# Reordering TensorE and VectorE work in the odd slots of an AdaLN state-space and channel-mix block

### What does this kernel compute?

```python
h = layernorm(x) * (1 + ca) + sa                       # "LN1"; sa, ca, ga, sb, cb, gb come from silu(c) @ wmod
omega = clip(softplus(h @ W_omega.T + b_omega), 1e-4, 100)
zeta  = sigmoid(h @ W_zeta.T + b_zeta)
A, S, d, F = omega**2, 1 / (1 + DT*DT*A), 1 - zeta, h @ W_B.T + b_B
def step(z, y):                                        # along the 2048 rows
    return d*(S*z - DT*A*S*y) + F[:M], d*(DT*S*z + S*y) + F[M:]
x = x + ga * (xs @ C.T + h @ D_mat.T)                  # xs are the states z, y
h = layernorm(x) * (1 + cb) + sb                       # "LN2"
xr = mu_r * h + (1 - mu_r) * previous_row(h)           # xk alike with mu_k
r  = sigmoid(xr @ W_r.T)
out = x + gb * (r * (relu(xk @ W_k.T)**2 @ W_v.T))
```

### Which lines change?

In the odd slot TensorE now makes the D and state products of unit u + 2 right behind LN2's transposes, then the first two transposed blocks of chunk q + 3, r, the other two blocks, and v. ScalarE squares relu ahead of the h blocks, and takes LN2's statistics earlier. VectorE's `output` is cut in two: `read_out` (the reading of ps_tv) and `gated_out` (gate and add). `read_out` of the even unit moves from the beginning of the odd slot into the end of the even slot, ahead of normalise2; the residual in the even slot is no longer interleaved with recurrence steps, the odd slot's extra six steps are gone, and h_low is done in two halves.

```diff
--- before.py
+++ after.py
@@ -465,17 +465,17 @@
                         pe.wait_ge(s_xs_lo, q + 2)
                         states_part(u + 2, ps_cd)
                 else:
-                    if q + 3 < NCHUNK:
-                        pe.wait_ge(s_xn1, q * TPC + 4 * TPC)
-                        pe.wait_ge(s_pev, q + 3)
-                        t1_blocks(q + 3, (0, 1))
                     if u + 2 < NUNIT:
                         pe.wait_ge(s_gated, u * TPU + 2 * TPU)
                         h_part(u + 2, ps_cd)
                         states_part(u + 2, ps_cd)
                     if q + 3 < NCHUNK:
+                        pe.wait_ge(s_xn1, q * TPC + 4 * TPC)
+                        pe.wait_ge(s_pev, q + 3)
+                        t1_blocks(q + 3, (0, 1))
+                    r_product(u)
+                    if q + 3 < NCHUNK:
                         rest_transposed_in(q + 3)
-                    r_product(u)
                 v_product(u)
 
 
@@ -721,20 +721,19 @@
                         squares1(q + 3)
                         normalise1(q + 3)
                 else:
-                    if next_t1:
-                        h_blocks(q + 3, (0, 1))
                     relu_squared(u)
-                    if next_t1:
-                        h_high(q + 3, (0, 1))
                     if next_mix:
                         mix_high(u + 1, 0)
                     if next_t1:
+                        h_blocks(q + 3, (0, 1))
+                        h_high(q + 3, (0, 1))
+                    if next_cd:
+                        statistics2(u + 2)
+                    if next_mix:
+                        mix_high(u + 1, 1)
+                    if next_t1:
                         h_blocks(q + 3, (2, 3))
                         h_high(q + 3, (2, 3))
-                    if next_mix:
-                        mix_high(u + 1, 1)
-                    if next_cd:
-                        statistics2(u + 2)
                     tanh(u)
 
 
@@ -841,16 +840,19 @@
                                       ALU.add, ALU.mult).then_inc(s_xn2, 1)
                     yield
 
-            def output(u):
-
-                if u % UPB == 0:
-                    dve.wait_ge(s_gate_b, u // UPB * 16 + 16)
+            def read_out(u):
+
                 for i in range(TPU):
                     dve.wait_ge(s_v, u * TPU + i + 1)
                     dve.wait_ge(s_rt, u * TPU + TPU + i + 1)
                     dve.scalar_tensor_tensor(rt[:, i, :], rt[:, i, :], 1.0, ps_tv[:, i, :], ALU.add, ALU.mult)\
                        .then_inc(s_rv, 1)
                     yield
+
+            def gated_out(u):
+
+                if u % UPB == 0:
+                    dve.wait_ge(s_gate_b, u // UPB * 16 + 16)
                 for i in range(TPU):
                     dve.wait_ge(s_rv, u * TPU + TPU + i + 1)
                     dve.tensor_tensor(rt[:, i, :], rt[:, i, :], gate_b[:, :], ALU.mult).then_inc(s_rvg, 1)
@@ -1143,9 +1145,10 @@
                 next_mix, next_cd, next_t1 = u + 1 < NUNIT, u + 2 < NUNIT, q + 3 < NCHUNK
                 if s + 1 == UPB and next_mix:
                     new_columns(b + 1, tab_m, cur_m, s_cur_m)
-                if u:
-                    beside(rec, output(u - 1), 2)
                 if u % 2 == 0:
+                    if u:
+                        beside(rec, read_out(u - 1), 2)
+                        beside(rec, gated_out(u - 1), 2)
                     if next_mix:
                         beside(rec, mixes(u + 1), 1)
                     beside(rec, k_low(u), 2)
@@ -1160,13 +1163,15 @@
                         run(mix_low(u + 1, 1))
                     take(rec, 2)
                     if next_cd:
-                        beside(rec, residual(u + 2), 1)
-                        take(rec, 4)
+                        run(residual(u + 2))
+                        take(rec, 3)
+                    beside(rec, read_out(u), 2)
+                    if next_cd:
                         beside(rec, normalise2(u + 2), 1)
                 else:
                     if s // 2 + 3 == CPB and next_t1:
                         new_columns(b + 1, tab_h, cur_h, s_cur_h)
-                    take(rec, 6)
+                    beside(rec, gated_out(u - 1), 2)
                     if next_mix:
                         beside(rec, mixes(u + 1), 1)
                     if next_cd:
@@ -1175,12 +1180,15 @@
                     if next_mix:
                         run(mix_low(u + 1, 0))
                     if next_t1:
-                        beside(rec, h_low(q + 3, range(KC)), 1)
+                        beside(rec, h_low(q + 3, (0, 1)), 1)
                     if next_mix:
                         run(mix_low(u + 1, 1))
                     if next_cd:
                         beside(rec, normalise2(u + 2), 1)
-            run(output(NUNIT - 1))
+                    if next_t1:
+                        beside(rec, h_low(q + 3, (2, 3)), 1)
+            run(read_out(NUNIT - 1))
+            run(gated_out(NUNIT - 1))
 
 
         @block.gpsimd
```

### What did one profiled run look like?

One profiled execution on the slowest core, in us unless ns is written; L12 is line 12 of the kernel. 1 busy time (PEld: TensorE's weight loads), 2 busy tenths in 40 slices (PEclk: granted clock), 3 DMA queues, 4 the chain that ended last, 5 costly groups with the idle time before them and its releaser, 6 DMA issues.

```text
span 1079.2 us, 14772 instructions
## 1 busy us (share of the span) xinstructions
PE 972.1 (90%) x4992; PEld 806.7 (75%) x4992; DVE 790.1 (73%) x2137; ACT 765.8 (71%) x1599; POOL 83.6 (8%) x123
## 2 busy tenths in 40 slices
PE   4856979899898989989898998989899898999997
PEld 1335768788687878868787886878788787887886
DVE  1477787695868868596886958688685967869663
ACT  6768867768777776877677687777768776764551
POOL 1350010100100010010100001010100101001000
PEclk9978989999899999999899998999999998999999
DMA  7551012020211202121120212112021211102001
GB/s 255 207 156 48 12 44 75 13 78 27 79 49 46 82 15 65 40 78 41 39 88 1 79 50 79 39 40 78 1 78 49 79 49 40 40 5 67 28 20 39
DMA packets 35259, 64.77 MB, mean 60 GB/s; under 512 B 3688, under 2 KB 4328, under 8 KB 35184
## 3 DMA queue, kind: packets, MB, share of 16 engines
q1 hardware_dynamic: 35184, 63.84, 17.6%
HBM read 47.02 MB, written 16.81 MB: 59 GB/s over the span
## 4 chain that ended last, share of the span: by engine, by line
PE 50%; ACT 28%; DVE 13%; issue 5%; DMA 2%; POOL 1%; SPq 1%; DVEq 0%; ACTq 0%
PE ps_kr L302 20%; PE ps_cd L302 12%; PE ps_tv L302 10%; ACT mix_full L596 5%; PE ps_pt L310 4%; ACT x_in L487 3%; ACT x_in L514 3%; DVE ee L892 2%; DVE mix_full L813 2%; ACT L561 2%; PE ps_pt L302 2%; PE ps_tv L344 2%; DVE x L832 1%; DVE rt L851 1%; ACT square_out L497 1%
## 5 line engine op out<-in xcount | busy, mean ns | idle before, releaser
L813 DVE SCALAR_TENSOR_TENSOR mix_full<-ps_tv,cur_m,mix_full 128x256 f32<-128x256 f32 x256 | 114.0, 477 | 15.4 <-ACT mix_full L596 15.3
L596 ACT ACTIVATE mix_full<-ps_tv,cur_m 128x255 f32<-128x255 f32 x256 | 119.6, 573 | 0.2 <-PE ps_tv L344 0.2
L615 ACT ACTIVATE kk<-ps_kr 128x512 f32<-128x512 f32 x64 | 36.4, 589 | 108.4 <-PE ps_kr L302 108.4
L1192 POOL TENSOR_SCALAR var<-sq 128x2 f32<-128x2 f32 (+1 forms) x48 | 16.4, 341 | 926.1 <-ACT square_out L497 926.1
L310 PE MATMUL ps_pt<-ident,x_in 128*128 128x128 f32 x256 | 46.8, 342 | 44.0 <-ACT x_in L514 36.1
L302 PE MATMUL ps_kr<-mix_k_hi,wk_hi 128*128 128x256 f32 x512 | 82.0, 282 | 0.2 <-issue 0.2
L302 PE MATMUL ps_kr<-mix_k_hi,wk_lo 128*128 128x256 f32 x512 | 81.4, 280 | 0.0
L302 PE MATMUL ps_kr<-mix_k_lo,wk_hi 128*128 128x256 f32 x512 | 81.4, 280 | 0.0
L302 PE MATMUL ps_cd<-wd_hi,h_hi 128*128 128x512 f32 x248 | 78.8, 445 | 0.0
L310 PEld LDWEIGHTS ps_pt<-ident,x_in 128*128 128x128 f32 x256 | 38.4, 177 | 50.8 <-ACT x_in L514 38.9
L302 PEld LDWEIGHTS ps_kr<-mix_k_hi,wk_hi 128*128 128x128 f32 x512 | 71.0, 189 | 4.7 <-issue 3.0
(11 more groups left out here) (172 smaller groups left out, 2395.8 us busy)
## 6 DMA issues: line engine op xcount, KB each, us to landing
x_in<-in_x SPq DMA_DIRECT2D x16, 1024.0 KB, 5.2
x<-in_x SPq DMA_DIRECT2D x32, 512.0 KB, 3.6
out<-x SPq DMA_DIRECT2D x32, 512.0 KB, 2.7
x<-in_wmod SPq DMA_DIRECT2D x4, 1024.0 KB, 6.5
mix_full<-in_wmod SPq DMA_DIRECT2D x2, 1024.0 KB, 7.4
x<-in_wd SPq DMA_DIRECT2D x1, 1024.0 KB, 4.9
x<-in_wr SPq DMA_DIRECT2D x1, 1024.0 KB, 7.4
x<-in_wv SPq DMA_DIRECT2D x1, 1024.0 KB, 5.5
```

Source lines behind the costliest of these rows:

```text
L596: mm = act.activation(mix[n][:, k, 1:UNIT], ps_tv[:, j, c * UNIT:(c + 1) * UNIT - 1], ACT.Identity, bias=cur_m[:, SHIFT + k:SHIFT + k + 1] ...
L615: act.activation(kk[:, i, :], ps_kr[:, i, :], ACT.Relu).then_inc(s_relu, 1)
L813: dve.scalar_tensor_tensor(mix[n][:, k, :], ps_tv[:, j, c * UNIT:(c + 1) * UNIT], cur_m[:, alpha + k:alpha + k + 1], mix[n][:, k, :], ALU. ...
L1192: pool.tensor_scalar(var[:, :], sq[:, :], 1.0 / D, EPS, ALU.mult, ALU.add).then_inc(s_var, 1)
```

### How long did it take before?

| | |
|---|---|
| median of 3 runs | 1082.84 us (1081.98 to 1085.07) |
| time of the profiled execution | 1081.86 us |
| its span | 1079.2 us |
| TensorE matmuls busy (PE) | 972.1 us, 90% |
| VectorE busy (DVE) | 790.1 us, 73% |
| ScalarE busy (ACT) | 765.8 us, 71% |
| GpSimd busy (POOL) | 83.6 us, 8% |
| mean granted TensorE clock | 0.954 of full speed |

### What happened to the run time?

Faster: a run takes 6.9% less time than it did.

The kernel after the change takes 1008.08 us (median of 4 runs, 1007.41 to 1009.5) against 1082.91 us before (median of 4, 1081.98 to 1085.07): a ratio of 0.9308, 95% interval 0.9291 to 0.9326. It is 74.8 us faster, more than was forecast.

A forecast was written before the change was run, and what follows sets the result against it. The prediction took TensorE to bound the kernel: 1083 us, less 69 us (33.0 + 16.1 us of stops, 20 us of low clock), plus 14 us for a new wait, gave 1028 us, range 1010 to 1052 us.

The forecast's parts named there:

- it stops twice in the odd slot: TensorE in the odd slot waits for x_in, 33.0 us in 12 waits, and for the ps_tv reading, 16.1 us in 12.
- the failed step: TensorE's odd slots: both stops and the slow clock behind them are worth at most 33.0 + 16.1 + 20 = 69 us.
- The low clock: Behind the odd slot's stops, transposes lose 0.93 and D matmuls 0.77 us: 1.7 us a chunk, some 20 us in 12.
- A new wait of about 1 us a chunk: Allowed for TensorE, which would reach v some 5.5 us earlier: 12 to 15 us in all with the clock.
- The strongest case against a gain: Even slot: recurrence steps delay mixes and ScalarE's projections, TensorE stops over 6 us a chunk, 1090 us; chance of slower 0.04.
- the ceiling: The most the change could gain in TensorE's odd slots: 33.0 + 16.1 + 20 = 69 us, down to 1014 us.
- the allowance: Time added back for a new TensorE wait of about 1 us a chunk with the clock: 14 us in the sum.

### Why was the forecast right in its mechanism and too small in its size?

The gain, 1082.9 to 1008.1 us, comes from two stops of TensorE in each chunk's odd slot, and from the low clock behind them. The sum, from the profiles of both kernels: 54.8 us of stops gone, 972.1 - 945.0 = 27.1 us of busy time gone, 7.2 us of waits come anew (2.3 us ahead of v, 2.6 us for tanh, 2.3 us for xs_lo), so 54.8 + 27.1 - 7.2 = 74.7 us, where 74.8 us were measured. That the stops are the cause is shown by runs: with one wait for x_in put back ahead of the D and state products, and nothing else altered, the changed kernel took 1041.8 us, 33.8 us more; and with VectorE's old list put back, by which the transposes of LN2 stopped again, it took 1041.0 us, 32.9 us more.

1. TensorE is the bound, and it stops twice in the odd slot, once for x_in and once for the reading of ps_tv; both stops go: right. The new order of TensorE's list removed the stop for x_in (35.8 us in 13 waits; in one odd slot x_in was now ready 5.1 us ahead of its transposes), the earlier reading of ps_tv removed the stop of LN2's transposes (19.0 us in 13 waits). With VectorE's old list in the changed kernel, the second came back alone (18.8 us in 13 waits), with other waits ahead of v, and the time was 1041.0 us.

2. The two stops and the clock are worth at most 69 us: mis-sized, and the failed step; they were worth 54.8 + 27.1 = 81.9 us. The stops, 5.7 us of the difference, were counted over 12 chunks, 49.1 us, from a view that began at 150 us. The first chunk's lay ahead of it:

```profile
144.74 1.09 PE L344 MATMUL ps_tv<-ident,xn 128*128 128x128 f32 x8 [2.90 <-DVE rt L851]
148.69 1.97 PE L310 MATMUL ps_pt<-ident,x_in 128*128 128x128 f32 x8 [2.86 <-ACT x_in L514]
```

The page of the kernel before has the whole: its transposes of x_in had waited 36.1 us. For 13 chunks it is 54.8 us.

3. The low clock costs 1.7 us a chunk, 20 us: mis-sized, the other 7 us of the failed step. It was read from one odd slot, and from the two rows next to the stop. For that slot the reading was right, but it is one of the six cheaper ones of 13. The windows of 10.02 us from the transposes on, four consecutive chunks of the kernel before (stretch, its length, PE busy and count, granted clock, DMA share, GB/s):

```profile
464.98:475.00 10.02, 10.02 (x47) 0.86 0.33 105
527.65:537.67 10.02, 10.02 (x38) 0.75 0.29 105
590.95:600.97 10.02, 10.02 (x44) 0.84 0.32 105
653.78:663.80 10.02, 10.02 (x37) 0.74 0.28 105
```

The engine is busy throughout, yet 0.14 to 0.16 of the clock is missing in one half of the chunks, 1.4 to 1.6 us, and 0.25 to 0.26 in the other, 2.5 to 2.6 us. The forecast had looked at the chunk of 590.95 us. In the dearer half the loss runs into a second group of matmuls:

```profile
527.65 1.97 PE L310 MATMUL ps_pt<-ident,x_in 128*128 128x128 f32 x8 [2.86 <-ACT x_in L514]
529.27 2.06 PE L302 MATMUL ps_cd<-wd_hi,h_hi 128*128 128x512 f32 x4
531.12 1.79 PE L302 MATMUL ps_cd<-wd_lo,h_hi 128*128 128x512 f32 x4
532.75 1.09 PE L302 MATMUL ps_cd<-wd_hi,h_lo 128*128 128x512 f32 x4
```

At full clock such a group takes 1.09 us; here two of them take 2.06 and 1.79 us. Over all chunks TensorE's busy time fell by 27.1 us, 2.1 us a chunk, and the clock missing in such windows behind all 13 stops adds up to 26.8 us. Not all of the 27.1 us need be the clock: the changed kernel with VectorE's old list, with a clock of 1.00 from 200 to 1000 us, was busy for 949.9 us, 4.9 us more than the changed kernel, so stops add some busy time at full clock too. The clock's part is thus an estimated 22 to 27 us. The share behind the stop is the lower of two levels: the granted clock between 590.9 and 592.6 us of the kernel before was 0.50, and 1.00 from 594.3 us on. The Trainium skill, "TensorE: Matmul & The Clock Gate", section "What's actually happening", says that the gate on this clock has two states, 1.2 and 2.4 GHz; by that, values such as 0.75 are averages over a stretch with both, and the 0.50 agrees.

4. A new wait of about 1 us a chunk comes ahead of the v product, 14 us with the clock: the place was right, the size twice too large (7.2 us of new waits of all kinds). v does wait now, in seven odd slots, in each of which the second kk_lo ends 0.1 us before it, but for 5.6 us in total where 3.3 us stood, since VectorE's new list brings kk_lo almost in time: with the old list in the changed kernel the wait was 15.4 us. And no clock was lost behind these waits, 1.4 us at the longest: the granted clock of the changed kernel is 1.00 in every stretch of 100 us from 200 to 1000 us.

5. The strongest case against a gain, that VectorE's recurrence steps pushed into the even slot stall TensorE there, 1090 us: did not come, but for one wait. At 929.8 us, in an even slot near the end, TensorE waited 2.3 us for xs_lo, and there the trace shows this chain: ScalarE had waited 3.3 us for VectorE's recurrence (the state) before it could write the states. The kernels with VectorE's new list all have this wait, those with the old one do not.

All the errors point the same way, the ceiling 13 us too low (69 against 81.9) and the allowance 7 us too high (14 against 7.2): 1028 us was forecast, with 1010 us as the lower end, and it was 1008.

The parts do not add up either. VectorE's list alone brought 40.3 us (1042.4 us), TensorE's and ScalarE's lists 41.6 us (1041.0 us), together 81.9 us, and all lists gave 74.8 us. Each part taken alone leaves one stop in the slot, and with it the clock or a part of the new waits. VectorE's part alone brought more than the 19.0 us that its stop had cost. In its profiled execution, whose span was 34.2 us shorter, the stops for x_in were also 4.1 us shorter in total, and TensorE's busy time was 10.1 us lower, since with only one stop left, of about 1.7 us and 2.7 to 3.8 us in turn, the clock fell in seven of the 13 chunks only. TensorE's and ScalarE's part removed 35.8 us of stops and 22.2 us of busy time (972.1 to 949.9 us), and brought 12.1 us of new waits ahead of v and 5.1 us for tanh. Which of the edits in VectorE's list beside the earlier reading of ps_tv matter was not tried. Why the stops alternate in length from chunk to chunk, and what sets which of them bring the clock down, was not settled.

### What carries over to other kernels?

Where the bounding engine waits for an operand in its own list, look for work in that list whose operands have long been ready and put it ahead of the wait; then ask the same of the engine that frees its buffers. Price a stop by its idle time plus the slow stretch behind it, take the latter over all instances (busy time of the same instructions, or granted clock by windows) and not from one, and count the instances over the whole run. Where stops alternate in length, look at two neighbours, and do not count on the length of a stop to tell whether the clock falls behind it.

### What did the runs show of the hardware?

The price of a stop is not in proportion to its length. The short single stops, 1.30 to 1.75 us, left the granted clock at 1.00 in the 7 to 8 us behind them: the twelve of 1.30 to 1.42 us in the changed kernel with VectorE's old list, and the six of 1.70 to 1.74 us in the changed kernel with the wait for x_in put back ahead of the D and state products.

Longer single stops could go either way, and their length did not say which. With that wait put back, one stop of 3.03 us was followed by a mean of 0.77 over 7 us (1.6 us lost), another of 3.03 us by 1.00, and one of 3.27 us by 0.59 (2.9 us lost). In the changed kernel with VectorE's old list stops of 2.50 and 2.86 us left the clock at 1.00. With only VectorE's list new, a stop of 2.33 us brought it to 0.76 over 7 us, while a stop of 2.34 us in the changed kernel left it at 1.00.

The fall can also come late: with only VectorE's list new, the eight transposes behind a stop of 2.71 us still took 1.09 us at 0.95, and the 1.8 us behind them ran at 0.50. And two stops close together, 1.3 and 2.86 us with eight transposes between them, were followed in the kernel before by 0.86 over 10 us in one chunk and 0.75 in the next: after stops of the same length the loss differed by 1.1 us. That a stop can thus cost nearly twice its idle time, or nothing beyond it, was not expected.
